# Feature-major stages with a LayerNorm scale carried per token, batches unrolled

## The diff under test

Stages 0 to 2 keep features on partitions: the stage matrix is the weight operand and the activations move, so the output is already what the next stage reads, and the transposes are gone. A LayerNorm is not divided out there. The squares of the four feature tiles are added on GpSimd, summed over partitions by matmuls with a matrix of ones, the diagonal of the result is picked out by VectorE, and the scale of each token is carried on: it multiplies the next stage's bias (shift), for which it is put on a diagonal and spread over all partitions by another matmul with ones. The last stage has tokens on partitions and divides by the scale. The slice products of the next batch are split, four behind stage 0 and four behind stage 1; the adapter products of the batch after that stand behind the groups of stages 1 and 2. The loop over batches is unrolled, and the adapter's sums stay in PSUM.

```diff
--- before.py
+++ after.py
...
+            def presum(b, j, n):
+                first, other = square[0], square[1 + (n - 1) % 2]
...
+                nc.gpsimd.tensor_tensor(first, first, other, ALU.add).then_inc(added[j], 1)
+            def norm(b, j):
+                total = v_col[:, j, :]
+                pool.wait_ge(picked[j], (b + 1) * NT)
+                own.inc(nc.gpsimd.tensor_tensor(total, q_col[:, j, :], eps_sum[:, :] if j == 0 else v_eps[:, j - 1, :],
+                                                ALU.add), pool)
...
+                own.inc(nc.gpsimd.tensor_tensor(root[:, :], total, minus_half[:, :], ALU.pow), pool)
...
+                    own.inc(nc.gpsimd.tensor_tensor(var[:, :], root[:, :], var[:, :], ALU.mult), pool)
+                    own.inc(nc.gpsimd.tensor_tensor(s_col[:, :], total, var[:, :], ALU.mult), pool)
+                    own.inc(nc.gpsimd.tensor_copy(s_high[:, :], s_col[:, :]), pool)
+                    nc.gpsimd.tensor_tensor(s_low[:, :], s_col[:, :], s_high[:, :].bitcast(F32),
+                                            ALU.subtract).then_inc(s_split[j], 1)
+                    own.inc(nc.gpsimd.tensor_tensor(v_eps[:, j, :], total, eps_col[:, :], ALU.mult), pool)
+                else:
...
+            for b in range(B):
...
+                presum(b, 0, 3)
+                norm(b, 0)
+                res_shift(b)
+                for j in (1, 2):
+                    for n in (1, 2, 3):
+                        presum(b, j, n)
+                    norm(b, j)
+            for i in range(NT):
+                token_scale(B - 1, i, 1)
...
+            def stage_square(b, j, m):
...
+                    nc.scalar.activation(place, bank[m][:, :], ACT.Square).then_inc(squared[j], 1)
+            def stage_out_high(b, j, m):
+                target_h = chain_in[j + 1][0]
...
+                    act.wait_ge(w_done[j], b * KT + m + 1)
+                    nc.scalar.activation(target_h[:, m, :], bank[m][:, :], ACT.Copy).then_inc(zhi[j], 1)
+            def total_high(b, j):
+                act.wait_ge(added[j], 3 * b + 3)
+                nc.scalar.activation(part_h[:, :], square[0], ACT.Copy).then_inc(sum_hi[j], 1)
...
+                spread_copy(b, 0)
+                if after:
+                    stack_a(b + 2, bank[6])
+                for m in range(KT):
+                    stage_square(b, 1, m)
+                    stage_out_high(b, 1, m)
+                    if more:
+                        turn_sin(b + 1, m, turn)
+                    if after and m > 0:
+                        lora_high(b + 2, m, bank[lora_bank(m)])
+                if after:
+                    lora_high(b + 2, KT, bank[lora_bank(KT)])
+                if not more:
+                    total_high(b, 1)
+                for m in range(KT if more else 0):
+                    gate(b + 1, m, bank[4 + m % 2])
+                    if m == 0:
+                        total_high(b, 1)
+                if after:
+                    x_load(b + 2)
+                spread_copy(b, 1)
+                for m in range(KT):
+                    stage_out_high(b, 2, m)
+                    if m > 0:
+                        stage_square(b, 2, m - 1)
+                    if after and m > 0:
+                        lora_high(b + 2, KT + m, bank[lora_bank(KT + m)])
...
+            def stage_shift(b, j, m):
+                dve.wait_ge(y_mm[j], b * KT + m + 1)
+                dve.wait_ge(spread_in[j - 1], b + 1)
+                nc.vector.scalar_tensor_tensor(bank[m][:, :], spread, shift[:, j, m:m + 1], bank[m][:, :],
+                                               ALU.mult, ALU.add).then_inc(w_done[j], 1)
+            def stage_out_low(b, j, m):
+                target_h, target_l = chain_in[j + 1]
+                dve.wait_ge(zhi[j], b * KT + m + 1)
...
+                    low = nc.vector.tensor_tensor(target_l[:, m, :], bank[m][:, :], high, ALU.subtract)
+                low.then_inc(zlo[j], 1)
+            def total_low(b, j):
+                dve.wait_ge(sum_hi[j], b + 1)
+                nc.vector.tensor_tensor(part_l[:, :], square[0], part_h[:, :].bitcast(F32),
+                                        ALU.subtract).then_inc(sum_lo[j], 1)
+            def pick_column(b, j, source):
+                dve.wait_ge(sum_mm[j], b + 1)
+                for i in range(NT):
+                    cut = source[:, i * P:(i + 1) * P]
+                    nc.vector.scalar_tensor_tensor(cut, cut, 1.0, ident[:, :], ALU.mult, ALU.mult,
+                                                   accum_out=q_col[:, j, i:i + 1]).then_inc(picked[j], 1)
+            def diagonal(b, j):
...
+                    nc.vector.tensor_tensor(part[:, :].rearrange("p (i t) -> p i t", i=NT),
+                                            ident[:, :].unsqueeze(1).to_broadcast([P, NT, P]),
+                                            s[:, :].bitcast(F32).unsqueeze(2).to_broadcast([P, NT, P]),
+                                            ALU.mult).then_inc(diag_done[j], 1)
+            def last_out(b, i):
+                dve.wait_ge(y_mm[3], b * NT + i + 1)
+                dve.wait_ge(r_ready, b + 1)
+                nc.vector.scalar_tensor_tensor(bank[4 + i][:, :], bank[4 + i][:, :], r_last[:, i:i + 1], last_row,
+                                               ALU.mult, ALU.add).then_inc(v_done, 1)
...
+                for m in range(KT):
+                    stage_shift(b, 1, m)
+                    if after and m == 1:
+                        stack_q(b + 2, 0, bank[5])
+                    if after and m > 1:
+                        lora_sum(b + 2, m - 1, bank[lora_bank(m - 1)])
+                    stage_out_low(b, 1, m)
+                    if after and m > 1:
+                        lora_low(b + 2, m - 1, bank[lora_bank(m - 1)])
+                for c in (KT - 1, KT) if after else ():
+                    lora_sum(b + 2, c, bank[lora_bank(c)])
+                    lora_low(b + 2, c, bank[lora_bank(c)])
+                total_low(b, 1)
+                if more:
+                    h_product(b + 1, 0, turn, bank[4])
+                pick_column(b, 1, bank[6])
...
+                diagonal(b, 1)
...
+                for m in range(KT):
+                    stage_shift(b, 2, m)
+                    if after and m == 1:
+                        stack_q(b + 2, 1, bank[6])
+                    if after and m > 1:
+                        lora_sum(b + 2, KT + m - 1, bank[lora_bank(KT + m - 1)])
+                    stage_out_low(b, 2, m)
+                    if after and m > 1:
+                        lora_low(b + 2, KT + m - 1, bank[lora_bank(KT + m - 1)])
+                for c in (2 * KT - 1, 2 * KT) if after else ():
+                    lora_sum(b + 2, c, bank[lora_bank(c)])
+                    lora_low(b + 2, c, bank[lora_bank(c)])
+                if more:
+                    h_low(b + 1, 0, turn)
+                    h_low(b + 1, 1, turn)
...
+            for i in range(NT):
+                last_out(B - 1, i)
+            for i in range(NT):
+                gain_out(B - 1, i)
+            for i in range(NT):
+                finish(B - 1, i)
...
-            def stage_product(b, st, i, with_next):
...
+            def stage_group(b, st, m):
...
+                for k in range(KT):
+                    if st > 0 and m == 0:
+                        pe.wait_ge(zlo[st - 1], b * KT + k + 1)
+                    for n, (a, z) in enumerate(((stage_h, src_h), (stage_h, src_l), (stage_l, src_h))):
+                        last = nc.tensor.matmul(bank[m][:, :], a[:, st, k, c], z[:, k, :],
+                                                start=k == 0 and n == 0, stop=k == KT - 1 and n == 2)
+                last.then_inc(y_mm[st], 1)
+            def last_tile(b, i):
...
-            def transpose_tile(b, st, i):
...
-                for k in range(KT):
-                    last = nc.tensor.transpose(bank[4 + t % 2][:, k * P:(k + 1) * P], work[:, i, k * P:(k + 1) * P],
-                                               ident[:, :])
-                last.then_inc(t_mm, 1)
...
+                    for n, (z, a) in enumerate(((z_h, stage_h), (z_h, stage_l), (z_l, stage_h))):
+                        last = nc.tensor.matmul(bank[4 + i][:, :], z[:, k, t], a[:, 3, k, :],
+                                                start=k == 0 and n == 0, stop=k == KT - 1 and n == 2)
+                last.then_inc(y_mm[3], 1)
+            def column_sums(b, j, dst):
+                pe.wait_ge(sum_lo[j], b + 1)
+                nc.tensor.matmul(dst, ones_r[:, :], part_h[:, :], start=True, stop=False)
+                nc.tensor.matmul(dst, ones_r[:, :], part_l[:, :], start=False, stop=True).then_inc(sum_mm[j], 1)
+            def spread_scale(b, j, dst):
+                pe.wait_ge(diag_done[j], 2 * b + 2)
+                nc.tensor.matmul(dst, ones_r[:, :], part_h[:, :], start=True, stop=False)
```

(237 more changed lines are left out.)

572 lines of the change are left out of this document (299 added, 273 removed).

## The computation

```python
y = x @ W.T + delta                     # delta: adapter A, Bm, scalings picked by itok_B_0_6[b], rank 16
amp = sigmoid(y @ amp_w + amp_b)
ph = tanh(y @ ph_w + ph_b) * pi
h = (cos(ph) + sin(ph)) * amp
for l in range(2):
    ent = (h @ ent_w[l] + ent_b[l]) @ ent_pw[l] + ent_pb[l]
    h = layer_norm(h + ent, ln3_g[l], ln3_b[l])
    t = einsum('bsd,pdf->pbsf', h, path_w[l]) + path_b[l][:, None, None, :]
    h = layer_norm(h + sum(t * (cos(phase[l]) + sin(phase[l]))[:, None, None, :], axis=0), ln4_g[l], ln4_b[l])
out = x + h
```

## Baseline

| what | before |
|---|---|
| time, median of 3 runs | 468.74 us (467.3 to 468.82) |
| profiled execution, span | 466.5 us |
| busy in the span: TensorE, VectorE, ScalarE, GpSimd | 445.2, 298.9, 252.5, 147.6 us |
| TensorE busy in 177 to 187, 187 to 197, 197 to 207 us | 10.00 us each |
| TensorE busy from 261 to 342 us (one turn of the loop) | 79.07 of 81.00 us, granted clock 1.00 |
| TensorE busy from 424 to 457.9 us, and behind that | 33.87 of 33.90 us, then 0.00 of 8.60 us |

### Its profile

The page is one execution under the profiler, slowest core; times in us unless marked ns, Lnnn a source line. Parts: engine busy times, 40 slices in busy tenths (PEclk is TensorE's granted clock), DMA queues, the critical chain, the costliest instruction groups (busy, mean ns, idle before and its releaser), DMA issues.

```text
span 466.5 us, 6169 instructions
## 1 busy us (share of the span) xinstructions
PE 445.2 (95%) x1958; PEld 350.3 (75%) x1958; DVE 298.9 (64%) x393; ACT 252.5 (54%) x471; POOL 147.6 (32%) x301
## 2 busy tenths in 40 slices
PE   8999978999898999999999899999989999999992
PEld 7877756788777868777888677788777778878881
DVE  5794999968998385666155766505666741464454
ACT  6644645399875575444761644584164458324331
POOL 2002294021850002631006562101655110186424
PEclk9998989899999999999999999999999999999998
DMA  8480444525564210000003400000330000022002
GB/s 277 180 315 21 147 149 180 197 74 193 167 220 148 84 75 18 0 1 1 1 0 113 158 0 0 0 0 0 135 135 0 0 0 0 1 86 94 1 0 90
DMA packets 11702, 38.04 MB, mean 82 GB/s; under 512 B 1562, under 2 KB 1562, under 8 KB 10660
## 3 DMA queue, kind: packets, MB, share of 16 engines
q1 hardware_dynamic: 11252, 34.67, 21.1%
q10 hardware_dynamic: 432, 3.15, 1.9%
HBM read 33.61 MB, written 4.19 MB: 81 GB/s over the span
## 4 chain that ended last, share of the span: by engine, by line
issue 50%; POOL 19%; PE 17%; DVE 9%; ACT 4%; POOLq 1%; DVEq 0%; ACTq 0%
PE bank L1005 8%; PE bank L1018 6%; POOL root L426 4%; POOL raw L447 3%; DVE bias L787 2%; DVE z_l L781 2%; DVE h_l L781 2%; POOL raw L453 1%; POOL raw L406 1%; POOL var L424 1%; POOL work L411 1%; POOL var L429 1%; POOL corr L425 1%; PE bank L1181 1%; POOL var L428 1%
## 5 line engine op out<-in xcount | busy, mean ns | idle before, releaser
L1005 PE MATMUL bank<-stage_h,z_h 128*128 128x512 f32 x192 | 78.4, 408 | 0.0
L1005 PE MATMUL bank<-stage_h,z_l 128*128 128x512 f32 x192 | 75.5, 393 | 0.0
L1005 PE MATMUL bank<-stage_l,z_h 128*128 128x512 f32 x192 | 75.2, 392 | 0.0
L926 DVE SCALAR_TENSOR_TENSOR work<-bank,rstd,bias 128x512 f32<-128x512 f32 x48 | 36.0, 751 | 53.6 <-PE bank L1005 47.8
L424 POOL TENSOR_TENSOR var<-sumsq,eps_sum 128x2 f32<-128x2 f32 (+1 forms) x33 | 7.8, 237 | 194.8 <-ACT bank L673 194.8
L673 ACT ACTIVATE bank<-work 128x512 f32<-128x512 f32 x64 | 38.4, 599 | 56.4 <-DVE work L922 29.2
L664 ACT ACTIVATE z_h<-bank 128x512 fp32r<-128x512 f32 x48 | 28.6, 596 | 61.5 <-PE bank L1181 61.5
L1005 PE MATMUL bank<-x_h,mb_h 128*128 128x512 f32 x128 | 50.8, 397 | 0.0
L1005 PE MATMUL bank<-x_h,mb_l 128*128 128x512 f32 x128 | 49.9, 390 | 0.0
L1005 PE MATMUL bank<-x_l,mb_h 128*128 128x512 f32 x128 | 49.9, 389 | 0.0
L932 DVE TENSOR_TENSOR z_l<-bank,z_h 128x512 fp32r<-128x512 f32 x48 | 33.1, 691 | 21.5 <-ACT z_h L664 21.5
(11 more groups left out here) (179 smaller groups left out, 994.2 us busy)
## 6 DMA issues: line engine op xcount, KB each, us to landing
raw<-in_ent SPq DMA_DIRECT2D x24, 512.0 KB, 3.6
work<-in_ent SPq DMA_DIRECT2D x8, 512.0 KB, 3.7
raw<-in_xr SPq DMA_DIRECT2D x4, 1024.0 KB, 4.8
out<-raw SPq DMA_DIRECT2D x16, 256.0 KB, 2.4
raw<-in_path SPq DMA_DIRECT2D x6, 512.0 KB, 3.8
amp<-in_xt ACTq DMA_DIRECT2D x3, 1024.0 KB, 4.9
fold<-in_ap SPq DMA_DIRECT2D x8, 256.0 KB, 5.3
amp<-in_wc SPq DMA_DIRECT2D x4, 256.0 KB, 4.8
```

The costliest lines, as they stand in the source:

```text
L926: nc.vector.scalar_tensor_tensor(work[:, i, :], bank[i][:, :], rstd[:, n - NT:n - NT + 1], bias[:, st, :], ALU.mult, ALU.add).then_inc(v_d ...
L1005: last = nc.tensor.matmul(dst, a, b, start=n == 0, stop=n == len(passes) - 1)
```

## Forecast, written ahead of the run

The prediction took TensorE as the bound from 177 us on. Its terms, -8 + 17 + 10 + 30 + 5 - 2 = +52 us on 468.7 us, gave 521; it forecast 520 us, 492 to 544, slower 0.90.

## On the chip

Slower: a run takes 12.5% more time than it did.

The changed kernel takes 527.74 us (median of 4, 525.24 to 528.92) against 468.44 us: ratio 1.125, 95% interval 1.123 to 1.128. Its profiled execution has a span of 527.1 us.

A forecast was written before the change was run, and what follows sets the result against it.

The forecast's parts named there:

- TensorE's work: All batches: 48 transpose sets (17 us) go, 40 matmuls for column sums and spread scales (9 us) come: 8 us less.
- The last batch's chain of the carried scale: Last batch, after stages 0 and 1: TensorE waits in order for the scale's steps, 8 to 9 us each, 17 in all.
- 3 us or more between stages 2 and 3 in every batch: Between stages 2 and 3, no slice products cover the last feature tile's way through VectorE and ScalarE: 10 us in all.
- The adapter products: Batches 0 and 1: adapter products in TensorE's queue wait behind late VectorE and ScalarE steps: 30 us, with batch 0's stage 0.
- The tail: At the end, last-stage scales start only once the carried scale is known, then four GpSimd scale chains follow: 5 us more.
- Unrolling: Loop over batches: unrolling gives back 2 us of loop turns, an estimate.

## Afterwards

### Why the prediction was right

The change made the kernel 59 us slower (527.7 against 468.4 us), where 52 were forecast. The main cause: TensorE takes its queue in order, and the change put into it products whose operands other engines had not finished. The larger part is the adapter of a later batch, queued between the groups of stages 1 and 2 in batches 0 and 1: with the same instructions, but the adapter's VectorE and ScalarE steps earlier in their queues, the kernel took 501.7 us, 26 less; with those steps of batches 2 and 3 left out it took 496.7 us, 31 less. The second part is the chain that makes the carried LayerNorm scale in the last batch (batch 3, counted from 0), where no other batch's products cover it: without that chain for two stages the kernel took 507.5 us, 20 less. The two were not run together.

The Trainium skill, "PSUM — Partial Sum Buffer", section "Engine vs sequencer instructions", says that the queues of ScalarE, VectorE and GpSimd are strictly first in, first out and that matmuls start in program order. The trace agrees: ScalarE stood idle for 3.66 us in front of an adapter step whose sum VectorE had not reached, and the stage's next square, whose input was ready at 224.28 us, started only behind that step, at 225.41.

Step by step:

- TensorE's work, forecast 8 us less (48 sets of transposes at 0.35 us out, 40 matmuls in): the direction held, the first size was too small. In the last batch before, a product with its set of transposes takes 3.20 us against 12 x 0.23 without: 0.45 us a set, 21.6 us in all. By these prices the saving is 12 us, not 8, an estimate. Batch 2, free of waits for other batches, went from 79.6 to 71.1 us. But much of this 8.5 is the adapter of the next batch, which the kernel before did there, with a wait of 1.2 us for its rows; what the layout alone saves was not measured.
- The last batch's chain of the carried scale, forecast 17 us: 12.6 us of idle time, and 20.2 us less when it was left out, matmuls and half clock with it. Right in mechanism, a little small.
- 3 us or more between stages 2 and 3 in every batch, 10 in all, because a product needs all feature tiles: this step failed. In batch 2 TensorE went on at once, and about 0.4 us was lost: the tenth matmul started 0.50 us after the ninth instead of 0.23, the next one 0.34 us later. The wait for the last feature tile stands inside the product, in front of its last three matmuls of twelve; nine run first and cover it. In batches 0 and 1 the wait there, 1.2 us each, was for an adapter step; with the adapter's VectorE and ScalarE steps left out none was seen.
- The adapter products, forecast 30 us with 1.6 us behind each of four copies of picked adapter rows and 6 to 8 us at the end of four stages: the waits were 1.5 us and 5.2 to 6.3 us, and 6 us behind batch 0's first stage, some 35 us in all. Mechanism and sizes held; the forecast's own terms give 30 to 38 us without that first stage, so 30 was their lower end.
- The tail, forecast 5 us longer: 11.8 us behind the last matmul against 8.6, 3.2 longer.
- Unrolling, forecast 2 us less as loop turns that fall away: this step failed too, with a small term. In the kernel before matmuls went on 0.23 us apart from one turn to the next, so there was nothing to give back; the 2.4 us of idle time inside the loop were two waits for a copy of adapter rows. And the first stage starts 2.4 us later than before, behind the sums for the bias.
- Not in the sum: the clock. Behind the longer idle times the granted clock fell as low as 0.50, and matmuls started 0.43 us apart instead of 0.23. Added over these stretches this is some 16 us in the changed kernel and 9.5 with the adapter's steps early, an estimate from the start times. The total came out near the forecast by some luck: a term that was missing (16 us) and one that was wrong (10 us) partly cancelled.

The Trainium skill, "TensorE: Matmul & The Clock Gate", section "HAM oscillation — how this bites in real kernels", says that waits between bursts of matmuls bring the clock back to half rate, so that each burst starts slow. The trace agrees in the 0.43 us pitch. Twelve matmuls that nobody reads, put into each of four idle times of 3.2 to 3.7 us, made the kernel 4.5 us faster (523.3 us), but kept the full clock in one place of four; in the others it fell to half, with idle times of no more than 1.5 us around the filler. The section after it in the same page of the Trainium skill, "A second HAM failure mode: psum-queue depth-cycling", tells of a kernel whose short idle times between groups of matmuls had that effect. The three places agree. Why the first place differs, with idle times of the same lengths, is open.

What is left when both main parts are taken off is about 13 us (527.7 - 26.1 - 20.2 = 481.4 against 468.4, worked out, not run): the adapter of batch 1 behind batch 0's first stage (a 4.5 us wait and 2.4 us of half clock behind it), the 2.3 to 2.65 us that the adapter still costs at each of four stage ends, the tail and the start, less what the layout saves.

### What to carry to other kernels

Before adding work to a full in-order queue, write down for each piece which other engine's step releases it and what stands ahead of that step in its own queue; steps placed one turn late in two queues cost 26 us here with no instruction more. Pipelined filler (the next batch's products) is missing in the last batch, so a long cross-engine chain is paid there in full. A product that needs all tiles of its input still starts early if the wait for the last tile stands in front of the matmuls that use it.

### What the runs showed of the hardware

An idle time of TensorE can cost more than itself: with the granted clock at 0.50 a 512-column matmul started 0.43 us after the one before, so waits of 3.7 and 1.2 us were followed by twelve matmuls that cost 2.5 us extra. Behind a single wait of 1.5 us, at 220.25 us, the pitch stayed at 0.23. GpSimd's power of 128x4 elements took 1.02 us, that of 128x2 in the same kernel 0.70 us.
